# VectorE takes edge vectors and slot numbers from PSUM and forms the dot products in two halves

## The chip, the cores and the metric

The kernel runs on one core of one Trainium2 chip. The metric is device microseconds of that core for one execution. Instructions are told apart by their line in the kernel file (L780 and so on), and TensorE is PE, VectorE DVE, ScalarE ACT, GpSimd POOL in the profile.

## The reference

Two graph layers follow each other, each with a residual and a layer norm over 12,500 nodes of 160 floats (64 scalars, 32 vectors of three). 200,000 edges, sorted by their target node `dst`, carry `edge_attr_4` (one scalar `e0`, one vector `e1`) and an embedding of 8 (layer 0) or 16 (layer 1) numbers. Layer 1 reads, cut to its core:

```python
h = silu(edge_length_embedded @ fc_W1 / sqrt(16));  w = h @ fc_W2 / sqrt(64)   # 192 per edge; layer 0 has a second hidden layer, gelu
w_a, w_b, w_c, w_d = split(w, [64, 64, 32, 32])
ys0, ys1 = y0[edge_src], y1[edge_src]            # projected node rows, gathered
mid_a = w_a * ys0 * e0
mid_d = w_d * einsum('euc,ec->eu', ys1, e1) / sqrt(3)      # the dot product
mid_b = (w_b * ys0)[:, :, None] * e1[:, None, :]
mid_c = (w_c * e0)[:, :, None] * ys1
z0 = zeros.at[edge_dst].add(concat(mid_a, mid_d)); z1 = zeros.at[edge_dst].add(concat(mid_b, mid_c))
out = C_S * self_part + C_X * (z0 @ W_l2_0, z1 @ W_l2_1) * a
x = layernorm(x + out)
```

## The kernel before

The edges are cut into 196 groups of 8 tiles of 128 edges; a group's tiles go in four pairs q = 0 to 3. A first stage (up to about 110 us) projects all nodes and tests that the edges are laid out as the fast path needs. Then layer 0 and layer 1 run the same loop over the groups (`edge_pe`, `edge_dve`, `edge_act`, `edge_pool`, `edge_sp`), each engine with its own program in a fixed order, tied by counting semaphores. All buffers of a group's input are four deep (`UNROLL`), `w_ps` (PSUM banks 3 and 4) is two deep by q, and `prod` too.

Of group g, the engines do, in this order:

- GpSimd (L490) issues eight indirect DMAs, one for each tile, that gather the node rows into `gath`. It waits only for the slot numbers and for products of four groups earlier.
- TensorE, for q = 0 to 3: the edge weights of the next pair, `edge_weights` (128x384 matmuls into `w_ps[q % 2]`), then the scatter of pair q (8 passes of 128x64, `sel` against `prod`). After scatter 0 the projection of group g-1; after weights 2 and scatter 1, in layer 0 alone, the second hidden layer of g+1 (`h,weights`, 128x512); after scatter 2 the combination of g-1; after scatter 3 the first hidden layer of g+2 (`ea,weights`). Weights 0 of g+1 stand between scatter 2 and scatter 3 of g.
- VectorE, for q = 0 to 3: products of pair q (`pair_products`, three operations, L1000, L1003, L1006, which read `w_ps`); after q = 0 `prep` part 0 of g+1 (rel, slot_col, carry, a 128-element `sel` at L1114, place at L1118); after q = 1 `prep` part 1 (the 512-element `sel` at L1121, slots times edge vector); after q = 2 `gy` of g+1 (L987, gathered vectors times the edge vector, 768 elements); after q = 3 two additions into `dots` (L992, L995).
- ScalarE: evacuation of the aggregates of g-1, hidden layer 1 of g+1, `zrow` of g-1 (L655), hidden layer 2 of g+1 (layer 0), `zsum` of g-1 (L662).

Every fourth group also carries pieces of block work (a block is 256 finished nodes): `block_sums` and `block_moments` (L1025 to L1048), `block_base` (layer 0, L1064 and L1068), `block_invert` on VectorE; a square root, with a table load of its own, on ScalarE; in layer 0 transposes and matmuls for the next layer on TensorE. What orders the work is only this written order and the semaphores; there is no planner.

Of the kernel before, what the change touches and what calls it, by code (L numbers as in the profile page):

```python
# [27 lines left out]
ALU = mybir.AluOpType  # L28
# [3 lines left out]
P = 128  # L32
# [4 lines left out]
TILES = 8  # L37
# [23 lines left out]
DOTS = 3  # L61
# [98 lines left out]
TAIL = (Block(BLOCKS - 2, 1, (5, 4, 7)), Block(BLOCKS - 1, 2, (3, 0, 1)))  # L160
# [54 lines left out]
def turns(deep):  # L215

    order = ["l1", "h1"] + (["l2", "h2"] if deep else []) + ["gy", "gd1", "gd2"]
# [8 lines left out]
def build(nc, dram):  # L226
# [17 lines left out]
    with ExitStack() as ctx:  # L244
# [9 lines left out]
        w_ps = bank[3:5]  # L254

# [87 lines left out]
        for l in range(2):  # L343
            e = {n: sem(f"e{l}_{n}") for n in (
                "l1", "h1", "l2", "h2", "w", "prods", "scattered", "evac_b", "evac", "prep", "dots",
                "projected", "z", "combined", "zsum", "stored", "tick", "done",
                "turn", "g_gathered", "added", "acc_zeroed")}
            for n in ("loaded", "ea_in", "gathered"):
                e[n] = [sem(f"e{l}_{n}{b}") for b in range(UNROLL)]
# [143 lines left out]
        def edge_pool(pool, L):  # L493
            e = es[L.n]

            def body(g):
# [8 lines left out]
                for t in range(TILES):  # L505
                    gather_tile(gath[:, b, t, :], ints[:, b, t:t + 1], L.n, e["gathered"][b])
# [113 lines left out]
        def edge_act(act, L):  # L620
# [42 lines left out]

            def body(g):
# [4 lines left out]
                if g.has(-1):  # L669
                    zrows(g.plus(-1))  # L670
                if g.has(1) and L.deep:
                    hidden2(g.plus(1))
                if g.has(-1):
                    zsums(g.plus(-1))
# [15 lines left out]
            if L.deep:  # L690
                hidden2(G(None, 0))
            groups(act, body, LATE + 2)
# [73 lines left out]
        def _(act):  # L766
# [6 lines left out]
            scaled_rows(act)  # L773
            act.wait_ge(s["flag_set"], 1)
# [210 lines left out]
        def vector_times_y(rows, y):  # L985

            return nc.vector.tensor_tensor(  # L987
                gy[:, :, :].rearrange("p t (c u) -> p t c u", c=3), rows[:, :, 0:DV].rearrange("p t (c u) -> p t c u", c=3),
                y[:, :, 0:3].unsqueeze(3).to_broadcast([P, TILES, 3, MV]), ALU.mult)

        def sum_xy(out):
            return nc.vector.tensor_tensor(out, gy[:, :, 0:MV], gy[:, :, MV:2 * MV], ALU.add)  # L992

        def sum_z(out):
            return nc.vector.tensor_tensor(out, out, gy[:, :, 2 * MV:DV], ALU.add)  # L995
# [76 lines left out]
        def edge_dve(dve, L):  # L1072
            e = es[L.n]

            def prods(g, q):
                if q == 0:

                    dve.wait_ge(e["dots"], g.times(DOTS, DOTS))
# [7 lines left out]
            def prep(g, part):  # L1086
# [9 lines left out]
                if part == 0:  # L1096
# [4 lines left out]
                    if g.has(-UNROLL):  # L1101
# [11 lines left out]
                    own(1)  # L1113
                    step(nc.vector.tensor_tensor(  # L1114
                        sel[:, d, :, NB - 1, :], rel[:, :].unsqueeze(2).to_broadcast([P, TILES, SLOTS]),
                        c_(C_SLOT, SLOTS).unsqueeze(1).to_broadcast([P, TILES, SLOTS]), ALU.is_equal))
                    own(2)
                    step(nc.vector.tensor_scalar(place[:, b, :], c_(C_SLOT, P), slot_col[:, 0:1], None, ALU.is_equal))  # L1118
                else:
                    own(4)  # L1120
                    step(nc.vector.tensor_tensor(  # L1121
# [279 lines left out]
```

## Time and profile before

| | us |
|---|---|
| time, median of 3 runs | 4191.01 (4185.79 to 4197.40) |
| the profiled execution | 4187.39 |
| its span | 4185.5 |
| busy PE / DVE / ACT / POOL | 3984.1 / 2742.3 / 1677.5 / 3069.1 |
| gathers of layer 0, first to last start | 109 to 2106 |
| gathers of layer 1, first to last start | 2153 to 4146 |

A busy time is the sum of an engine's instructions. PE's matmuls overlap, so its busy time says that it nearly always had work, not that it ran at its peak. POOL's gap of 0.30 us ahead of each gather is counted as issue, not as busy. The stage boundaries come from the gathers' starts in the timeline.

### The profile page before, as it was taken

To read this page: it belongs to the slowest core of one execution; us is meant where nothing else is said; L and a number is where in the kernel's file an instruction comes from. 1 tells how busy PE (TensorE), PEld (TensorE's weight loads), DVE (VectorE), ACT (ScalarE), POOL (GpSimd) and SP (SyncE) were. 2 spreads that over 40 slices of the span, in tenths; PEclk is the share of its full clock that TensorE was granted. 3 is DMA by queue.
4 is the path that set the end of the run, shared out by engine and by line. 5 is a ranking of instruction groups with operands and counts; after the bars stand their busy time and mean duration, and the time that the engine had idled before them with its cause. 6 is when DMAs were issued, how large, how long until landed. Compare 5 with 4: busy or idle time off the path is not lost.

```text
span 4185.5 us, 87280 instructions
## 1 busy us (share of the span) xinstructions
PE 3984.1 (95%) x21614; PEld 2963.5 (71%) x21614; DVE 2742.3 (66%) x9405; ACT 1677.5 (40%) x4599; POOL 3069.1 (73%) x3154
## 2 busy tenths in 40 slices
PE   7899999999999999999979998999999999999997
PEld 4677777777777777777756776777776677777766
DVE  2576767677676767767646666666666666666665
ACT  6244444444444444444423333333333333333333
POOL 2777777777777777777747777777777777777774
PEclk9899999999999999999979899989899988998998
DMA  8533333333333333333323333333333333333333
GB/s 260 155 92 93 88 94 89 91 90 91 93 87 93 90 90 89 91 93 88 92 61 88 89 91 88 92 91 87 92 88 91 90 91 90 87 91 88 92 88 69
DMA packets 409765, 396.94 MB, mean 95 GB/s; under 512 B 187184, under 2 KB 346032, under 8 KB 409712
## 3 DMA queue, kind: packets, MB, share of 16 engines
q0 software_dynamic: 150528, 257.10, 26.6%
q1 hardware_dynamic: 231584, 112.64, 10.8%
q10 hardware_dynamic: 27600, 26.60, 1.9%
q8 instruction: 20, 0.33, 0.0%
q14 instruction: 33, 0.27, 0.0%
HBM read 331.60 MB, written 64.43 MB: 95 GB/s over the span
## 4 chain that ended last, share of the span: by engine, by line
PE 52%; POOL 29%; issue 12%; DMA 3%; DVE 1%; ACT 1%; POOLq 0%; ACTq 0%; SPq 0%; DVEq 0%
PE bank L780 52%; POOL gath L490 29%; DMA gath<-f,ints 2%; DMA ysb<-in_y 1%; DVE prod L1003 0%; ACT two L758 0%; DMA f<-two 0%; PE bank L802 0%; PE bank L803 0%; DVE prod L1000 0%; DVE prod L1006 0%; DMA xT<-in_xT 0%; DVE stats L1041 0%; ACT two L757 0%; SPq L366 0%
## 5 line engine op out<-in xcount | busy, mean ns | idle before, releaser
L490 POOL DMA_INDIRECT gath<-f,ints x3136 | 3036.0, 968 | 1004.3 <-issue 972.0
L780 PEld LDWEIGHTS bank<-sel,prod 128*128 128x128 f32 x12544 | 1716.7, 200 | 645.0 <-DVE prod L1006 196.9
L780 PE MATMUL bank<-sel,prod 128*128 128x64 f32 x12544 | 1662.8, 278 | 133.9 <-DVE prod L1006 113.6
L780 PE MATMUL bank<-weights,h 128*128 128x384 f32 x3136 | 1414.2, 534 | 0.0
L1000 DVE TENSOR_TENSOR prod<-bank,gath 128x256 f32<-128x256 f32 x1568 | 663.9, 423 | 825.0 <-PE bank L780 791.9
L780 PEld LDWEIGHTS bank<-weights,h 128*128 128x128 f32 x3136 | 519.7, 198 | 362.7 <-issue 245.3
L987 DVE TENSOR_TENSOR gy<-gath,ysb 128x768 f32<-128x768 f32 x392 | 375.8, 959 | 413.3 <-DMA gath<-f,ints 412.5
L662 ACT ACTIVATE zsum<-bank 128x161 f32<-128x161 f32 x392 | 120.0, 306 | 1128.3 <-PE bank L780 1111.0
L1003 DVE TENSOR_TENSOR prod<-bank,gath 128x192 f32<-128x192 f32 x1568 | 545.1, 348 | 0.0
L574 ACT ACTIVATE h<-bank 128x512 f32<-128x512 f32 x588 | 351.2, 597 | 434.1 <-PE bank L780 425.5
L780 PE MATMUL bank<-ea,weights 32*128 32x512 f32 x784 | 453.1, 658 | 8.3 <-DMA ea<-in_ea 4.9
L567 ACT ACTIVATE zA<-bank 64x128 f32<-64x128 f32 x1568 | 427.6, 273 | 23.4
L559 ACT ACTIVATE zB<-bank 96x128 f32<-96x128 f32 (+1 forms) x784 | 211.7, 270 | 403.6 <-PE bank L780 393.4
L1006 DVE TENSOR_TENSOR prod<-bank,dots 128x64 f32<-128x64 f32 x1568 | 336.6, 215 | 0.0
L655 ACT ACTIVATE zrow<-bank 128x161 f32<-128x161 f32 x392 | 119.9, 306 | 410.8 <-PE bank L780 409.7
L1121 DVE TENSOR_TENSOR sel<-sel,ysb 128x512 f32<-128x512 f32 x392 | 267.7, 683 | 0.0
L780 PEld LDWEIGHTS bank<-weights,zA 128*128 128x128 f32 x1568 | 235.4, 206 | 0.0
L780 PE MATMUL bank<-weights,zA 128*128 128x97 f32 (+1 forms) x1568 | 232.8, 274 | 0.0
L780 PE MATMUL bank<-weights,zB 128*128 128x161 f32 x784 | 212.7, 355 | 3.7 <-ACT zA L567 3.6
L780 PE MATMUL bank<-h,weights 128*128 128x512 f32 x392 | 213.5, 627 | 0.7 <-ACT h L574 0.7
L780 PE MATMUL bank<-zrow,place 128*128 128x161 f32 x784 | 197.0, 334 | 0.4 <-ACT zrow L655 0.4
L995 DVE TENSOR_TENSOR dots<-dots,gy 128x256 f32<-128x256 f32 x392 | 167.3, 427 | 13.4
(76 smaller groups left out, 2534.0 us busy)
## 6 DMA issues: line engine op xcount, KB each, us to landing
gath<-f,ints POOLq DMA_INDIRECT x3136
acc<-zsum SPq DMA_DIRECT2D x392, 80.5 KB
rows_in<-acc SPq DMA_DIRECT2D x98, 161.0 KB, 2.9
ea<-in_ea SPq DMA_DIRECT2D x196, 64.0 KB
rows_in<-in_x SPq DMA_DIRECT2D x14, 560.0 KB, 4.6
f<-two ACTq DMA_DIRECT2D x14, 560.0 KB, 5.1
base<-base SPq DMA_DIRECT2D x14, 560.0 KB
xT<-base SPq DMA_DIRECT2D x49, 160.0 KB, 3.0
```

The source lines that it names most:

```text
L490: nc.gpsimd.indirect_dma_start(g_out, None, f_dram[l][:, :], bass.IndirectOffsetOnAxis(ap=idx, axis=0)).then_inc(done, 16)
L559: last = nc.scalar.activation(by_tile(cols, zB[rows, :]), cols(aggB_ps[rows, :], c), ACT.Copy)
L567: last = nc.scalar.activation(by_tile(cols, out), cols(bank_a[rows, :], c), ACT.Copy)
L574: return nc.scalar.activation(out, ps[:, :], L.func, scale=fan_in ** -0.5)
L662: nc.scalar.activation(zsum[:, g.b, :], z_ps[:, 0:ZW], ACT.Copy).then_inc(e["zsum"], 1)
L780: return nc.tensor.matmul(out, lhsT, rhs, start=start, stop=stop)
L987: return nc.vector.tensor_tensor(gy[:, :, :].rearrange("p t (c u) -> p t c u", c=3), rows[:, :, 0:DV].rearrange("p t (c u) -> p t c u", c= ...
L995: return nc.vector.tensor_tensor(out, out, gy[:, :, 2 * MV:DV], ALU.add)
L1000: nc.vector.tensor_tensor(out[:, :, 0:P].rearrange("p h (k u) -> p h k u", k=2), w3[:, :, 0:P].rearrange("p h (k u) -> p h k u", k=2), row ...
L1003: nc.vector.tensor_tensor(out[:, :, P:P + DV].rearrange("p h (c u) -> p h c u", c=3), w3[:, :, P:P + MV].unsqueeze(2).to_broadcast([P, 2, ...
L1006: return nc.vector.tensor_tensor(out[:, :, P + DV:PN], w3[:, :, P + MV:WN], dot, ALU.mult)
L1121: step(nc.vector.tensor_tensor(sel[:, d, :, 0:NB - 1, :], sel[:, d, :, NB - 1, :].unsqueeze(2).to_broadcast([P, TILES, NB - 1, SLOTS]), ys ...
```

## The change

ScalarE copies each group's `ysb` (32 floats per partition) twice into PSUM, into spare columns of `w_ps[0]` and `w_ps[1]` (`y_into`), and once at the start the 16 slot numbers into both banks. VectorE's `gy`, and both `sel` operations, read these instead of SBUF. `gy` and the sum over the three components are made for four tiles at a time (`dot(g, 0)` after the products of q = 2, `dot(g, 1)` after those of q = 3), the sum by one `tensor_reduce` over a strided view instead of two additions. The gathers count on two semaphores, one for each half of a group. New waits keep VectorE and ScalarE out of a bank while TensorE writes it. Two tail blocks move to other banks. What is cut below is the general path, which this input doesn't take, and names.

```diff
@@ -58,7 +58,8 @@
 EA_ROWS = 32
 EPS = 1e-5
 PREP = 6
-DOTS = 3
+HALF = TILES // 2
+DOTS = 4
 SPAN_STEPS = 15
 PAIR = 2
 BLOCKS = NT // PAIR
@@ -252,6 +253,8 @@
         aggA_ps = [bank[0], bank[2]]
         aggB_ps, hid_ps, z_ps = bank[1], bank[5], bank[7]
         w_ps = bank[3:5]
+        y_ps = [ps[:, 2 * WN:2 * WN + 4 * TILES].rearrange("p (t c) -> p t c", c=4) for ps in w_ps]
+        slot_ps = [ps[:, 2 * WN + 4 * TILES:2 * WN + 4 * TILES + SLOTS] for ps in w_ps]
 
         row_ps, quad_ps = bank[3:5], [bank[0], bank[2]]
 
...
@@ -503,7 +506,7 @@
                     pool.wait_ge(e["prods"], g.times(PAIRS, -PAIRS * (UNROLL - 1)))
                     pool.sem_inc(e["tick"], 1)
                 for t in range(TILES):
-                    gather_tile(gath[:, b, t, :], ints[:, b, t:t + 1], L.n, e["gathered"][b])
+                    gather_tile(gath[:, b, t, :], ints[:, b, t:t + 1], L.n, e[f"gathered_half{t // HALF}"][b])
             groups(pool, body, 1)
 
         def edge_pool_general(pool, L):
@@ -661,6 +664,12 @@
                     act.wait_ge(e["stored"], g.times(16, -16 * (UNROLL - 1)))
                 nc.scalar.activation(zsum[:, g.b, :], z_ps[:, 0:ZW], ACT.Copy).then_inc(e["zsum"], 1)
 
+            def y_into(k, g, pairs):
+
+                act.wait_ge(e["loaded"][g.b], g.slot_count(32))
+                act.wait_ge(e["w"], g.times(PAIRS, pairs))
+                nc.scalar.activation(y_ps[k], ysb[:, g.b], ACT.Copy).then_inc(e["y"], 1)
+
             def body(g):
                 if g.has(-1):
                     evac(g.plus(-1))
@@ -668,8 +677,12 @@
                     hidden1(g.plus(1))
                 if g.has(-1):
                     zrows(g.plus(-1))
+                if g.has(1):
+                    y_into(0, g.plus(1), 3 - PAIRS)
                 if g.has(1) and L.deep:
                     hidden2(g.plus(1))
+                if g.has(1):
+                    y_into(1, g.plus(1), 4 - PAIRS)
                 if g.has(-1):
                     zsums(g.plus(-1))
                 if L.deep:
@@ -689,6 +702,7 @@
             hidden1(G(None, 0))
             if L.deep:
                 hidden2(G(None, 0))
+            y_into(0, G(None, 0), 1)
             groups(act, body, LATE + 2)
             last, before = G(None, GROUPS - 1), Block(BLOCKS - 3)
             evac(last)
@@ -771,6 +785,9 @@
             act.dma_start(wt[1][:, :], dram["w1"]).then_inc(s["weights_in1"], 16)
             act.wait_ge(s["attr_in"], 16)
             scaled_rows(act)
+            act.wait_ge(s["consts_in"], 16)
+            for slots in slot_ps:
+                nc.scalar.activation(slots, c_(C_SLOT, SLOTS), ACT.Copy)
             act.wait_ge(s["flag_set"], 1)
             for l in range(2):
                 choose(act, edge_act, edge_act_general, layers[l])
@@ -982,17 +999,19 @@
             choose(pe, edge_pe, edge_pe_general, layers[1])
 
 
-        def vector_times_y(rows, y):
+        def half_of(h):
+            return slice(h * HALF, (h + 1) * HALF)
+
+        def vector_times_y(rows, y, h):
 
             return nc.vector.tensor_tensor(
-                gy[:, :, :].rearrange("p t (c u) -> p t c u", c=3), rows[:, :, 0:DV].rearrange("p t (c u) -> p t c u", c=3),
-                y[:, :, 0:3].unsqueeze(3).to_broadcast([P, TILES, 3, MV]), ALU.mult)
-
-        def sum_xy(out):
-            return nc.vector.tensor_tensor(out, gy[:, :, 0:MV], gy[:, :, MV:2 * MV], ALU.add)
-
-        def sum_z(out):
-            return nc.vector.tensor_tensor(out, out, gy[:, :, 2 * MV:DV], ALU.add)
+                gy[:, half_of(h), :].rearrange("p t (c u) -> p t c u", c=3),
+                rows[:, half_of(h), 0:DV].rearrange("p t (c u) -> p t c u", c=3),
+                y[:, half_of(h), 0:3].unsqueeze(3).to_broadcast([P, HALF, 3, MV]), ALU.mult)
+
+        def sum_xyz(out, h):
+            return nc.vector.tensor_reduce(out[:, half_of(h), :], gy[:, half_of(h), :].rearrange("p t (c u) -> p t u c", c=3),
+                                           AXX, ALU.add)
 
         def pair_products(out, w, rows, dot):
 
@@ -1073,9 +1092,9 @@
             e = es[L.n]
 
             def prods(g, q):
-                if q == 0:
-
-                    dve.wait_ge(e["dots"], g.times(DOTS, DOTS))
+                if q % 2 == 0:
+
+                    dve.wait_ge(e["dots"], g.times(DOTS, q + 2))
                 dve.wait_ge(e["w"], g.times(PAIRS, q + 1))
                 if g.j is not None or g.c * PAIRS + q >= 2:
 
@@ -1111,26 +1130,38 @@
                     step(nc.vector.scalar_tensor_tensor(out=carry[:, b, 0:1], in0=window, scalar=c_(C_PART, 1),
                                                         in1=window_before, op0=ALU.subtract, op1=ALU.is_equal))
                     own(1)
+
+                    if g.has(-1):
+                        dve.wait_ge(e["w"], g.times(PAIRS, 2 - PAIRS))
+                    else:
+                        dve.wait_ge(e["y"], 1)
+                    slots = slot_ps[1 if g.has(-1) else 0]
                     step(nc.vector.tensor_tensor(
                         sel[:, d, :, NB - 1, :], rel[:, :].unsqueeze(2).to_broadcast([P, TILES, SLOTS]),
-                        c_(C_SLOT, SLOTS).unsqueeze(1).to_broadcast([P, TILES, SLOTS]), ALU.is_equal))
+                        slots.unsqueeze(1).to_broadcast([P, TILES, SLOTS]), ALU.is_equal))
                     own(2)
                     step(nc.vector.tensor_scalar(place[:, b, :], c_(C_SLOT, P), slot_col[:, 0:1], None, ALU.is_equal))
                 else:
                     own(4)
+                    if g.has(-1):
+                        dve.wait_ge(e["y"], g.times(2, 0))
                     step(nc.vector.tensor_tensor(
                         sel[:, d, :, 0:NB - 1, :],
                         sel[:, d, :, NB - 1, :].unsqueeze(2).to_broadcast([P, TILES, NB - 1, SLOTS]),
-                        ysb[:, b].unsqueeze(3).to_broadcast([P, TILES, NB - 1, SLOTS]), ALU.mult))
-
-            def dot(g, k):
-
-                if k == 0:
-                    dve.wait_ge(e["gathered"][g.b], g.slot_count(16 * TILES))
-                    vector_times_y(gath[:, g.b], ysb[:, g.b]).then_inc(e["dots"], 1)
-                else:
-                    dve.wait_ge(e["dots"], g.times(DOTS, k))
-                    (sum_xy if k == 1 else sum_z)(dots[:, g.b % 2]).then_inc(e["dots"], 1)
+                        y_ps[0].unsqueeze(3).to_broadcast([P, TILES, NB - 1, SLOTS]), ALU.mult))
+
+            def dot(g, h):
+
+                dve.wait_ge(e[f"gathered_half{h}"][g.b], g.slot_count(16 * HALF))
+                if g.has(-1) and h == 0:
+                    dve.wait_ge(e["y"], g.times(2, 1))
+                elif g.has(-1):
+
+                    dve.wait_ge(e["w"], g.times(PAIRS, 1))
+                y = y_ps[1 if g.has(-1) and h == 0 else 0]
+                vector_times_y(gath[:, g.b], y, h).then_inc(e["dots"], 1)
+                dve.wait_ge(e["dots"], g.times(DOTS, 2 * h + 1))
+                sum_xyz(dots[:, g.b % 2], h).then_inc(e["dots"], 1)
 
             def body(g):
                 after = g.plus(1)
@@ -1142,8 +1173,6 @@
                             prep(after, q)
                         else:
                             dot(after, q - 2)
-                        if q == 3:
-                            dot(after, 2)
                     if q == 1:
                         blk = block_at(g, LATE, 1)
                         if blk:
...
```

## Rows read from the trace of the kernel before

**Rows 1.** The windows view, two stretches: us, busy us of each engine (instructions), granted clock, DMA.

```profile
400.00:807.60 407.60, 406.32 (x2282) 299.66 (x2281) 285.15 (x971) 182.88 (x490) 309.94 (x321) 1.00 0.38 91
2300.00:2900.00 600.00, 567.42 (x3070) 428.92 (x3069) 398.21 (x1390) 219.48 (x607) 456.17 (x473) 0.92 0.38 90
```

**Rows 2.** The chain that ended last, shares, 600 to 800 us, then 2400 to 3900 us.

```profile
by line: PE bank L780 98.8%; PE bank L802 0.5%; PE bank L803 0.5%; issue 0.3%
...
by line: POOL gath L490 55.3%; issue 22.5%; PE bank L780 13.4%; DMA gath<-f,ints 3.8%; DMA ysb<-in_y 1.3%; DVE prod L1003 0.9%; DVE prod L1006 0.5%; DVE prod L1000 0.4%; SPq L366 0.3%; DVE stats L1041 0.3%; POOLq L130 0.2%; POOLq L503 0.2%;
```

**Rows 3.** The waits: who for whom, us in total, times, longest.

```profile
DVE gy L987 <- DMA gath<-f,ints: 412.5, 318, 12.9
```

**Rows 4.** Timeline, TensorE and VectorE, a plain group of layer 0: start, us taken.

```profile
701.55 0.42 DVE L1000 TENSOR_TENSOR prod<-bank,gath 128x256 f32<-128x256 f32 x1 [1.22 <-PE bank L780]
703.10 0.81 PE L780 MATMUL bank<-weights,h 128*128 128x384 f32 x2
703.75 1.00 PE L780 MATMUL bank<-sel,prod 128*128 128x64 f32 x8
703.95 0.42 DVE L1000 TENSOR_TENSOR prod<-bank,gath 128x256 f32<-128x256 f32 x1
704.55 0.22 DVE L1006 TENSOR_TENSOR prod<-bank,dots 128x64 f32<-128x64 f32 x1
705.19 0.81 PE L780 MATMUL bank<-weights,h 128*128 128x384 f32 x2
705.83 1.00 PE L780 MATMUL bank<-sel,prod 128*128 128x64 f32 x8
706.76 1.12 PE L780 MATMUL bank<-ea,weights 32*128 32x512 f32 x2
```

**Rows 5.** Groups by line and shape: count, busy us, mean ns, idle before.

```profile
L490 POOL DMA_INDIRECT gath<-f,ints x3136 | 3036.0, 968 | 1004.3 <-issue 972.0 <-DMA ysb<-in_y 30.2 <-DVE prod L1006 2.1
L987 DVE TENSOR_TENSOR gy<-gath,ysb 128x768 f32<-128x768 f32 x392 | 375.8, 959 | 413.3 <-DMA gath<-f,ints 412.5
L992 DVE TENSOR_TENSOR dots<-gy 128x256 f32<-128x256 f32 x392 | 163.2, 416 | 0.1
L567 ACT ACTIVATE zA<-bank 64x128 f32<-64x128 f32 x1568 | 427.6, 273 | 23.4
L579 ACT ACTIVATE std<-std 128x2 f32<-128x2 f32 x98 | 19.9, 203 | 17.1 <-DVE std L1048 16.0
L1251 DVE TENSOR_REDUCE worst<-gath 128x1 f32<-128x1568 f32 x4 | 7.0, 1783 | 0.1
```

**Rows 6.** Timeline, layer 1: a gather, and scatter three started late, behind VectorE.

```profile
2408.24 0.95 POOL L490 DMA_INDIRECT gath<-f,ints  x1 [0.30 <-issue]
2410.02 0.97 PEld L780 LDWEIGHTS bank<-sel,prod 128*128 128x128 f32 x8 [0.55 <-DVE prod L1006]
2411.05 1.12 PE L780 MATMUL bank<-ea,weights 32*128 32x512 f32 x2
```

**Rows 7.** Timeline, layer 0, group that carries block work on VectorE: base, then moments.

```profile
714.00 0.16 DVE L1064 COPY own_gain<-attr_b 128x2 f32 x1
714.70 0.41 DVE L1000 TENSOR_TENSOR prod<-bank,gath 128x256 f32<-128x256 f32 x1
716.22 0.55 DVE L1041 BATCH_NORM_STATS2 stats<-resid 128x6 f32<-128x160 f32 x2
717.22 1.12 PE L780 MATMUL bank<-ea,weights 32*128 32x512 f32 x2
717.45 0.42 DVE L1000 TENSOR_TENSOR prod<-bank,gath 128x256 f32<-128x256 f32 x1
719.02 1.00 PE L780 MATMUL bank<-sel,prod 128*128 128x64 f32 x8
```

**Rows 8.** Timeline, layer 0, group behind two ScalarE table loads: zrow copy, scatter two.

```profile
732.54 0.30 ACT L655 ACTIVATE zrow<-bank 128x161 f32<-128x161 f32 x1
734.65 1.00 PE L780 MATMUL bank<-sel,prod 128*128 128x64 f32 x8
```

More of the change, by code:

```diff
@@ L157, in reused @@
         return self.slot == 0 and (not isinstance(self.i, int) or self.i > 0)
-TAIL = (Block(BLOCKS - 2, 1, (5, 4, 7)), Block(BLOCKS - 1, 2, (3, 0, 1)))
+TAIL = (Block(BLOCKS - 2, 1, (5, 6, 7)), Block(BLOCKS - 1, 2, (2, 0, 1)))
 def block_at(g, lag, c):
@@ L215, in turns @@
 def turns(deep):
-    order = ["l1", "h1"] + (["l2", "h2"] if deep else []) + ["gy", "gd1", "gd2"]
+    order = ["l1", "h1"] + (["l2", "h2"] if deep else []) + ["gy0", "dots0", "gy1", "dots1"]
     for q in range(PAIRS):
@@ L345, in build @@
                 "l1", "h1", "l2", "h2", "w", "prods", "scattered", "evac_b", "evac", "prep", "dots",
-                "projected", "z", "combined", "zsum", "stored", "tick", "done",
+                "projected", "z", "combined", "zsum", "stored", "tick", "done", "y",
                 "turn", "g_gathered", "added", "acc_zeroed")}
-            for n in ("loaded", "ea_in", "gathered"):
+            for n in ("loaded", "ea_in", "gathered_half0", "gathered_half1"):
                 e[n] = [sem(f"e{l}_{n}{b}") for b in range(UNROLL)]
@@ L1165, in edge_dve @@
             prep(first, 1)
-            for k in range(DOTS):
-                dot(first, k)
+            for h in range(2):
+                dot(first, h)
             groups(dve, body, LATE + 2)
@@ L1190, in done @@
                     ins.then_inc(e["turn"], 1)
-                turn("gy")
-                dve.wait_ge(e["g_gathered"], i * (16 * TILES) + 16 * TILES)
-                done(vector_times_y(gath[:, 0], ysb[:, 0]))
-                turn("gd1")
-                done(sum_xy(dots[:, 0]))
-                turn("gd2")
-                done(sum_z(dots[:, 0]))
+                for h in range(2):
+                    turn(f"gy{h}")
+                    dve.wait_ge(e["g_gathered"], i * (16 * TILES) + 16 * TILES)
+                    done(vector_times_y(gath[:, 0], ysb[:, 0], h))
+                    turn(f"dots{h}")
+                    done(sum_xyz(dots[:, 0], h))
                 for q in range(PAIRS):
```

## The prediction

> **What bounds the kernel now.** I first split the run by stages with the windows, since the shares of the whole mix two layers. In layer 0 TensorE is busy 406.32 of 407.60 us, at the full granted clock of 1.00 (2.4 GHz); in layer 1 it is busy 567 of 600 at a clock of 0.92 [rows 1]. The chain of waits, read for one stretch of each layer, agrees: in layer 0 it stays on TensorE (98.8%), in layer 1 it lies on the gathers that GpSimd issues, 55.3% and the 22.5% of issue between them [rows 2]. So layer 0 is bound by TensorE's own instructions and layer 1 by GpSimd's rate. The waits add that VectorE's gy often waits for the gather's landing, 412.5 us in all [rows 3]: the gathers are just in time. The last count of a windows row is GpSimd's: 321 gathers in 407.6 us of layer 0, 1.27 us for one and 10.2 us for a group of eight; 473 in 600 us of layer 1, 10.15 us for a group [rows 1]. Both layers run at one pace, for two reasons.
>
> An undisturbed gather takes 0.95 us with 0.30 of issue ahead of it [rows 6], and the mean is 968 ns [rows 5]. Eight undisturbed ones make 10.0 us; the stretched ones add some 0.17 us to a group.
>
> **The change, on VectorE's duration.** Durations go by element count. L987 takes 959 ns for 768 elements, L992 416 for 256 [rows 5], which is 543/512 = 1.06 ns for an element and some 0.15 us fixed. Half of gy is then about 0.56 us, and as its successor waits for its end, 0.59 from start to start. The reduction reads 384 elements: L1251 has 1783 ns for 1568 contiguous ones [rows 5], 1.04 each with some 150 fixed, so 0.55 us, 0.47 to the next independent start. The strided view is not in the trace: from 0.45 to 0.85 us (double for each element), and I take 0.55, the nearest row. A PSUM operand costs nothing that shows: L1000, which reads `w_ps`, takes 0.42 us for 256 elements [rows 4], L992 with SBUF alone 0.416 [rows 5]. So the selects keep their durations (the large one 0.60 from start to start, by its 512 elements); the unknown is 0.02 us each to either side. Together VectorE gains 0.4 us a group, against an occupancy of 285 in 408 us: it has the room, if not the place.
>
> The Trainium skill (VectorE: DVE Perf Modes, the section on the TRN2 errata) puts a PSUM source at 62 cycles of 0.96 GHz more than an SBUF one, 65 ns. By it the half gy that stands on the path below, and in some groups a select, would cost 0.065 more, and layer 0 would lose about 15 to 25 us more. The trace has 0.42 against 0.416 for that step, and I go by the trace.
>
> **On ScalarE** two copies of 32 elements come in. L579 takes 203 ns for 2 elements, L567 273 for 128 [rows 5]: between 0.20 and 0.27, I take 0.23. That is 0.46 us a group on an engine busy 183 of 408 us [rows 1]. Behind each copy's wait stand hidden layer 2 and zsum, whose own inputs come later anyway, so nothing is late by the queue itself.
>
> **Where the waits land.** This decides. Take the plain group of layer 0 [rows 4]; engines see each other's ends 0.04 us later (weights end 703.91, products start 703.95).
>
> Second copy, gy and scatter 3. The copy into bank 4 waits for weights 3 (L780, 703.10, ends 703.91). Before, gy ran ahead of that moment and the products of q = 3 started at 703.95, ended at 704.77; scatter 3 came at 705.83: 1.06 us of room. Now, in VectorE's order, the first half of gy, its reduction and then the products stand behind the copy: copy 703.95 to 704.18, gy half 704.23, reduction 704.82, products 705.29, end 705.29 + 0.82 = 706.11. A scatter that VectorE holds up starts its weight load 0.05 us later and the next matmul follows 1.03 us behind that (2410.02 to 2411.05 in [rows 6]), so first hidden layer at 707.20 where it was 706.76: **+0.44 us for TensorE**, which had no slack.
>
> First copy and scatter 2. It waits for weights 2, which end where the products of q = 2 start (701.55). The 512-element select, until now in the idle time before them, comes behind: copy to 701.78, select 0.60 to 702.43, products end 703.25. Scatter 2 is at 703.75: hidden, 0.5 us of room.
>
> Second half, slot numbers. The second gy half waits for weights 0 of the next group (end 706.00) but VectorE comes free at 706.04 only; gy and reduction 1.06, products of q = 0 end at 707.92, scatter 0 is due above 1.0 us later. The small select waits for weights 1; it and place delay the products of q = 1 by 0.42, with 0.8 of room. Hidden. The first half no longer needs the last four gathers, which helps only where gathers are late.
>
> Groups with block work. In the second of four, block_base comes between reduction and products of q = 3: 0.70 us (714.00 to 714.70), and moments of 1.23 (716.22 to 717.45) before the next products [rows 7]. The same sum: scatter 3's follower goes from 717.22 to 718.36, +1.14; the products of the next q = 0 end at 720.31, where scatter 0, 719.02 before, is due at 720.16: +0.32 with the late start's surcharge. Third group: base without the gain copy, about 0.35: +0.78. Fourth: ScalarE comes out of two table loads, zrow is at 732.54, the first copy at 732.84, then select and invert (0.4); products 2 end near 735.0, scatter 2 was at 734.65 [rows 8]: +0.5. Its scatter 3 is then no later.
>
> Four groups: 0.44 + 1.46 + 0.78 + 0.5 = 3.2, 0.80 a group. The first 12 groups have no blocks, +0.44. Layer 0: 184 x 0.80 + 12 x 0.44 = **+152 us**. Four steps that are 0.03 us off each move this by 25; the reduction at its upper end, 0.3 us more, by 60; copy and reduction at their lower ends and no surcharge on the late weight load take 0.25 off a group, 50. So +95 to +215.
>
> Layer 1 has no hidden layer 2 (about 1 us: like hidden layer 1 it is one 512-column matmul, which takes 1.12 at 706.76 [rows 4]) and no TensorE block work (an estimate from what is left of the cycle, 0.6), so TensorE needs about 8.6 of 10.15 us. Here weights 3 follow scatter 1 at once; the first copy puts products 2 some 0.6 late, with moments and sums 2.3 in one group of four, 1.0 in another: (0.6 + 2.3 + 0.6 + 1.0)/4 = 1.1. That is 9.7 us, still under GpSimd's 10.0 to 10.15. So stalls are hidden as long as the clock is full. But the clock is at 0.92 [rows 1]: in the lowered level (1.2 GHz) TensorE falls behind by about 0.08 x 2 x 10.15 / 2 = 0.8 us a group, which the slack of 1.5 now swallows and 0.4 does not. Against it stand the stretched gathers: at best 0.15 a group back, -30 us. Bounds -30 and +90 ((9.7 + 0.8 - 10.15) = 0.35, x 196 = 69, and blocks); I take +20.
>
> Against the profiled execution's 4187.4 us (its span 4185.5 and 1.9 around it; the median of three, 4191.0, is 3.6 above): 4187 + 152 + 20 = 4359, and **4360** beside the median.
>
> **Rivals.** (a) **Faster: the port.** A VectorE operation with two SBUF inputs holds up a gather in its middle; the change takes the second away from gy, both selects and the sums. Every gather is at 0.95: 8 x 0.02 = 0.17 us a group, in both layers if the pace of layer 0 is really GpSimd's (its gathers are just in time [rows 3]): 392 x 0.17 = 67, 4187 - 67 = 4120, 4154 with layer 1 alone. It decides only if copy, half gy and reduction together stay under the 1.06 us of room before scatter 3; they come to 1.34. Against it: TensorE is busy 99.7% of layer 0 at full clock, so faster gathers buy nothing there. The Trainium skill (SBUF — State Buffer, the section on its two separate sides) says the same of the port, that it is an exclusive lock which a VectorE operation with two SBUF inputs takes against GpSimd; the 968 against 0.95 agrees in kind. Chance 0.08.
> (b) **The clock falls.** Layer 0 has held 1.00 because TensorE never paused. With pauses of 0.4 to 1.1 us it may do what layer 1 does; at a mean of 0.92 in both layers layer 0 gives 0.8 x 196 = 157 us more, 4516. For it: layer 1's clock. Against it: TensorE there idles 15% of a group, layer 0 then only 7%. Chance 0.14.
> (c) **Half of it hides.** The products of q = 3 and the blocks' pieces slip into room that I have counted away, and layer 1 gets its full 30: 4187 + 75 - 30 = 4232. Chance 0.11.
> (d) **No visible change:** stalls of layer 0 and gains cancel. Chance 0.03.
> (e) My forecast, 0.64.
>
> The range that leaves 2 in 10 out: 4245 to 4480. A change under 0.3% (13 us) can't be told from none. Faster 0.08, same 0.03, slower 0.89.
>
> **What would show it.** In the timeline of layer 0 each scatter 3 has idle PE weight loads of about 0.4 us put down to DVE prod, and the period of four groups is near 44 us, from 40.8. The products of q = 3 start 1.3 us behind the end of weights 3. The y copies take 0.2 us. GpSimd's gathers run ahead of use in layer 0 (gy's wait for DMA nearly gone), and the mean gather is near 0.95. Layer 1 has 10.0 to 10.4 us a group. It is wrong if TensorE still has no idle time in layer 0, if the strided reduction is far from 0.55 us, or if PE's clock in layer 0 leaves 1.00.

## The result

The changed kernel takes 4344.12 us (median, 4331.09 to 4345.69), the kernel before 4191.29 beside it: a ratio of 1.0363, 95% interval 1.0348 to 1.0378. The forecast was 4360, in a range of 4245 to 4480, and slower. The total is near by luck: it is the sum of two terms that both missed, one to each side.

The profiled execution has a span of 4343.9 us, 158.4 longer. The gathers' starts in the timeline cut it in stages: from the first gather of layer 0 to the first of layer 1 it was 2043.5 us and is 2237.9 (**+194**), from there to the last gather of layer 1 it was 1992.8 and is 1962.5 (**-30**); what stands before and after gives back the remaining 6. I had +152 and +20.

The windows view, first of the kernel before, then of the changed one: a stretch of layer 0 and one of layer 1 (us, busy us of PE, PEld, DVE, ACT, POOL with counts, granted clock, DMA share, GB/s). They answer to [rows 1].

```profile
400.00:2200.00 1800.00, 1768.24 (x9817) 1300.42 (x9815) 1229.15 (x4190) 789.66 (x2118) 1334.17 (x1379) 0.98 0.37 89
2400.00:3900.00 1500.00, 1424.31 (x7637) 1083.35 (x7637) 992.13 (x3453) 543.88 (x1505) 1141.08 (x1178) 0.91 0.38 90
```

```profile
400.00:2200.00 1800.00, 1740.98 (x9109) 1238.24 (x9108) 1180.07 (x4034) 798.92 (x2278) 1209.25 (x1279) 0.95 0.32 82
2400.00:3900.00 1500.00, 1390.56 (x7817) 1020.96 (x7816) 1077.51 (x3672) 607.61 (x1831) 1134.99 (x1199) 0.97 0.36 91
```

The last count is the gathers. (The first row of before runs some 100 us past its layer 0; its clock in layer 0 alone is the 1.00 of [rows 1].) In layer 1 the same 1500 us hold 1199 gathers where they held 1178, and the clock is 0.97 where it was 0.91. In layer 0 the clock has fallen to 0.95. In neither kernel do layer 1's gathers pause: in the waits of GpSimd for 2400 to 3900 us no gap ahead of a gather is longer than 0.3 us (us, times, longest; before, then changed).

```profile
POOL gath L490 <- issue: 352.3, 1156, 0.3
POOL gath L493 <- issue: 357.4, 1173, 0.3
```

The waits of the changed kernel (who for whom: us, times, longest) show the new ones; gy's wait for the gathers, 412.5 before [rows 3], is 112.4:

```profile
PEld bank L797 <- DVE prod L1025: 673.3, 804, 1.8
DVE sel L1148 <- ACT bank L671: 596.7, 382, 3.6
DVE gy L1007 <- ACT bank L671: 251.1, 202, 5.0
DVE gy L1007 <- DMA gath<-f,ints: 112.4, 101, 3.8
```

And its groups by line and shape, the counterpart of [rows 5]: the halves of gy, the strided reduction, the copies, and the gathers.

```profile
L493 POOL DMA_INDIRECT gath<-f,ints x3136 | 2969.8, 947 | 1234.5 <-issue 1003.2 <-DMA ysb<-in_y 149.3 <-DVE prod L1025 82.0
L1013 DVE TENSOR_REDUCE dots<-gy 128x128 f32<-128x384 f32 x784 | 465.5, 594 | 27.0
L1007 DVE TENSOR_TENSOR gy<-gath,bank 128x384 f32<-128x384 f32 x784 | 432.6, 552 | 444.5 <-ACT bank L671 251.1 <-DMA gath<-f,ints 112.4 <-PE bank L797 64.4
L671 ACT ACTIVATE bank<-ysb 128x32 f32<-128x32 f32 x782 | 157.4, 201 | 583.6 <-PE bank L797 576.3
```

**The plain group of layer 0**, to be laid beside [rows 4]. Timeline of the changed kernel, ScalarE, VectorE and TensorE (start, us taken, idle before):

```profile
661.21 0.20 ACT L671 ACTIVATE bank<-ysb 128x32 f32<-128x32 f32 x1 [0.78 <-PE bank L797]
661.44 0.69 DVE L1148 TENSOR_TENSOR sel<-sel,bank 128x512 f32<-128x512 f32 x1 [1.59 <-ACT bank L671]
662.04 0.42 DVE L1019 TENSOR_TENSOR prod<-bank,gath 128x256 f32<-128x256 f32 x1
662.76 0.81 PE L797 MATMUL bank<-weights,h 128*128 128x384 f32 x2
663.60 0.20 ACT L671 ACTIVATE bank<-ysb 128x32 f32<-128x32 f32 x1
663.84 0.56 DVE L1007 TENSOR_TENSOR gy<-gath,bank 128x384 f32<-128x384 f32 x1 [0.98 <-ACT bank L671]
664.43 0.59 DVE L1013 TENSOR_REDUCE dots<-gy 128x128 f32<-128x384 f32 x1
664.94 0.41 DVE L1019 TENSOR_TENSOR prod<-bank,gath 128x256 f32<-128x256 f32 x1
665.80 1.10 PE L797 MATMUL bank<-sel,prod 128*128 128x64 f32 x8
666.84 1.12 PE L797 MATMUL bank<-ea,weights 32*128 32x512 f32 x2
```

Weights 3 start at 662.76, and VectorE waits idle until the second copy is done. Counted from there, gy's half starts at +1.08 (forecast +1.13), the products of q = 3 at +2.18 (forecast +2.19), the first hidden layer at +4.08, where it stood at +3.66 [rows 4]: 0.42 us of TensorE's time, forecast 0.44.

**Four groups**, by the starts of the first hidden layer. Timeline of TensorE, changed kernel:

```profile
646.67 1.12 PE L797 MATMUL bank<-ea,weights 32*128 32x512 f32 x2
656.56 1.12 PE L797 MATMUL bank<-ea,weights 32*128 32x512 f32 x2
...
678.40 1.12 PE L797 MATMUL bank<-ea,weights 32*128 32x512 f32 x2
689.84 1.12 PE L797 MATMUL bank<-ea,weights 32*128 32x512 f32 x2
```

With 666.84 from the fence above the steps are 9.89, 10.28, 11.56 and 11.44 us; before they were 9.99, 9.86, 10.46 and 10.46. The sum, 43.17, is 2.4 us above the 40.76 of before: 0.60 us a group. That is the stall by itself, for this cycle ran at full clock and the next did not (windows, changed kernel):

```profile
646.67:689.84 43.17, 41.74 (x229) 29.48 (x229) 29.55 (x102) 19.91 (x58) 29.74 (x32) 1.00 0.32 81
689.84:737.80 47.96, 46.52 (x230) 33.12 (x229) 29.50 (x103) 20.13 (x58) 30.29 (x33) 0.89 0.30 77
```

The same work takes 4.8 us more in the second, at a clock of 0.89. Over layer 0 the 18 cycles of four without a drop have a mean of 10.80 us a group and all 43 one of 11.27; the kernel before has 10.19 in all of its cycles, at full clock. So layer 0 loses 0.61 us a group by stalls and 0.47 by the clock (a drop lowers it from 2.4 to 1.2 GHz). Over the 172 groups of these cycles that is 105 and 81 us. Of the +194 the other 8 fall behind group 187. The first 16 groups take 170 us in both kernels: the plain ones among them go from 9.47 to 10.02 us, and a slower start before makes up for it.

### The profile page after: what moved, and what is told of

The parts are those of the page before. It is cut to its first block, busy times and chain, and to the rows that moved or that the text cites. A ratio compares the mean times of both kernels' runs of the same rounds, so it can differ in the third digit from the quotient of the medians.

```text
span 4343.9 us, 89832 instructions
## 1 busy us (share of the span) xinstructions
PE 4044.6 (93%) x21614; PEld 2903.5 (67%) x21614; DVE 2878.3 (66%) x9797; ACT 1834.1 (42%) x5383; POOL 3002.9 (69%) x3154
## 4 chain that ended last, share of the span: by engine, by line
PE 53%; POOL 20%; issue 12%; DVE 9%; DMA 3%; ACT 2%; DVEq 1%; POOLq 0%; ACTq 0%; SPq 0%
PE bank L797 53%; POOL gath L493 20%; DVE gy L1007 3%; DVE prod L1019 2%; DMA gath<-f,ints 2%; DVE prod L1022 2%; DVE prod L1025 1%; ACT bank L671 1%; DVE base L1087 0%; ACT two L772 0%; DVE dots L1013 0%; DMA f<-two 0%; PE bank L819 0%; PE bank L820 0%; DMA xT<-in_xT 0%
## 5 line engine op out<-in xcount | busy, mean ns | idle before, releaser
L493 POOL DMA_INDIRECT gath<-f,ints x3136 | 2969.8, 947 | 1234.5 <-issue 1003.2
L797 PEld LDWEIGHTS bank<-sel,prod 128*128 128x128 f32 x12544 | 1662.7, 198 | 869.4 <-DVE prod L1025 586.6
L797 PE MATMUL bank<-sel,prod 128*128 128x64 f32 x12544 | 1684.1, 279 | 231.1 <-DVE prod L1025 209.4
L1007 DVE TENSOR_TENSOR gy<-gath,bank 128x384 f32<-128x384 f32 x784 | 432.6, 552 | 444.5 <-ACT bank L671 251.1
L1148 DVE TENSOR_TENSOR sel<-sel,bank 128x512 f32<-128x512 f32 x392 | 269.5, 688 | 610.4 <-ACT bank L671 596.7
L1019 DVE TENSOR_TENSOR prod<-bank,gath 128x256 f32<-128x256 f32 x1568 | 654.3, 417 | 16.2 <-PE bank L797 5.1
L1013 DVE TENSOR_REDUCE dots<-gy 128x128 f32<-128x384 f32 x784 | 465.5, 594 | 27.0
L671 ACT ACTIVATE bank<-ysb 128x32 f32<-128x32 f32 x782 | 157.4, 201 | 583.6 <-PE bank L797 576.3
L1139 DVE TENSOR_TENSOR sel<-rel,bank 128x128 f32<-128x128 f32 x392 | 112.1, 286 | 201.3 <-PE bank L797 184.6
```

Source lines behind the costliest of these rows:

```text
L493: nc.gpsimd.indirect_dma_start(g_out, None, f_dram[l][:, :], bass.IndirectOffsetOnAxis(ap=idx, axis=0)).then_inc(done, 16)
L671: nc.scalar.activation(y_ps[k], ysb[:, g.b], ACT.Copy).then_inc(e["y"], 1)
L797: return nc.tensor.matmul(out, lhsT, rhs, start=start, stop=stop)
L1007: return nc.vector.tensor_tensor(gy[:, half_of(h), :].rearrange("p t (c u) -> p t c u", c=3), rows[:, half_of(h), 0:DV].rearrange("p t (c ...
L1013: return nc.vector.tensor_reduce(out[:, half_of(h), :], gy[:, half_of(h), :].rearrange("p t (c u) -> p t u c", c=3), AXX, ALU.add)
L1019: nc.vector.tensor_tensor(out[:, :, 0:P].rearrange("p h (k u) -> p h k u", k=2), w3[:, :, 0:P].rearrange("p h (k u) -> p h k u", k=2), row ...
```

## The experiments

Theory W: layer 0 is slower because VectorE's first half waits for the copy behind weights 3; rival O: it is the added work on VectorE. Theory P: layer 1 is faster because VectorE's operations no longer have two SBUF inputs while GpSimd issues; rival H: it is the halves. "Full clock" is the mean of the cycles of four groups without a drop, groups 16 to 187; layer 1 is the mean over the same groups, and a gather the mean over both layers.

| kernel | time, us | ratio to before, 95% | layer 0, us a group (full clock) | layer 1 | gather, ns |
|---|---|---|---|---|---|
| before | 4188 to 4191 | 1 | 10.19 (10.19) | 10.19 | 968 |
| changed | 4344.1 | 1.0363 (1.0348 to 1.0378) | 11.27 (10.80) | 10.02 | 947 |
| halves alone | 4194.0 | 1.0013 (1.0004 to 1.0023) | 10.19 (10.19) | 10.23 | 972 |
| first half from SBUF | 4247.8 | 1.0146 (1.0129 to 1.0163) | 10.66 (10.46) | 10.05 | 954 |
| waits, SBUF reads | 4390.7 | 1.0492 (1.0467 to 1.0517) | 11.20 (10.80) | 10.29 | 978 |
| one copy, early | 4238.3 | 1.0123 (1.0104 to 1.0142) | 10.69 (10.47) | 10.01 | 947 |
| both halves early | 4169.8 | 0.9957 (0.9944 to 0.9971) | 10.33 (10.33) | 10.02 | 947 |
| select behind products | 4146.7 | 0.9903 (0.9888 to 0.9918) | 10.20 (10.20) | 10.04 | 947 |
| whole gy | 4285.2 | 1.0219 (1.0197 to 1.0240) | 10.79 (10.54) | 10.08 | 955 |
| layer 1 only | 4151.0 | 0.9913 (0.9898 to 0.9928) | 10.19 (10.19) | 9.96 | 958 |

In the last row the gathers are at 969 ns in layer 0 and 947 in layer 1. Its 9.96 is taken, like the column, from TensorE's starts; the gathers' own starts over the same groups give 10.01. The diffs are cut to what matters, and `...` stands for what is left out.

**Halves alone.** The changed kernel without `y_into`, the slot copies and their waits:

```diff
-                if g.has(1):
-                    y_into(0, g.plus(1), 3 - PAIRS)
...
-                if g.has(1):
-                    y_into(1, g.plus(1), 4 - PAIRS)
...
-                        y_ps[0].unsqueeze(3).to_broadcast(...)
+                        ysb[:, b].unsqueeze(3).to_broadcast(...)
...
-                y = y_ps[1 if g.has(-1) and h == 0 else 0]
+                y = ysb[:, g.b]
```

> The halves and the reductions alone: no copies into PSUM, edge vectors and slot numbers read from SBUF, none of the waits that the copies brought. W: layer 0 at 10.2 to 10.35 us a group (TensorE-bound as before the change). O: above 11.0. For layer 1, P: gathers stretched by gy and the selects, mean 955 to 968 ns, 10.08 to 10.17 us a group, time 4175 to 4205. Rival H (the halves made layer 1 faster): 10.01 us a group in layer 1, time near 4160.

Measured: 10.19 us a group and a full clock in layer 0. Halving and the strided reduction cost nothing where no copy stands ahead of them, so O falls. Layer 1 gained nothing, so H falls: it is at 10.23 us a group and the mean gather at 972 ns, both even a little above the 10.08 to 10.17 and 955 to 968 that P had. The time is 0.13% above the kernel before.

**First half from SBUF.** The second copy is gone and with it the wait of the half that runs ahead of products 3; the first copy and the wait for weights 0 stay:

```diff
-                if g.has(1):
-                    y_into(1, g.plus(1), 4 - PAIRS)
...
-                if g.has(-1) and h == 0:
-                    dve.wait_ge(e["y"], g.times(2, 1))
-                elif g.has(-1):
+                if g.has(-1) and h == 1:
                     dve.wait_ge(e["w"], g.times(PAIRS, 1))
-                y = y_ps[1 if g.has(-1) and h == 0 else 0]
+                y = ysb[:, g.b] if h == 0 else y_ps[0]
```

> The changed kernel, but the first half of gy reads the edge vectors from SBUF, so it needs no wait for weights 3, and the second copy of ScalarE into bank 4 is gone. Theory W (the loss of layer 0 is the wait of the first half for the copy behind weights 3): layer 0 goes from 11.24 us a group to 10.3 to 10.5, its clock back to 1.00, time 4160 to 4210. Rival O (the loss is the added work on VectorE: halves and reductions): layer 0 stays above 11.0, time 4310 to 4345. Theory P (the gain of layer 1 is the shared port) has some gathers stretched again, mean 950 to 960 ns.

Measured: 4248, between the two expectations. 96 of the 153 us are back: 0.34 us a group of stall and 0.27 of clock in layer 0, less some 12 us in layer 1, whose mean gather is at 955 ns again, as P has it. W holds for the larger part and is not the whole: 0.27 us a group of stall stay, and they stand in two of four groups (steps of 10.27, 9.86, 10.46 and 11.25 us), behind the table loads and behind the moments. The plain group's 0.42 is gone to the last hundredth (9.86 as before), which pins that stall on this wait.

**Waits, SBUF reads.** Copies and waits of the changed kernel, with VectorE reading `ysb` and the constants:

```diff
-                        slots.unsqueeze(1).to_broadcast([P, TILES, SLOTS]), ALU.is_equal))
+                        c_(C_SLOT, SLOTS).unsqueeze(1).to_broadcast([P, TILES, SLOTS]), ALU.is_equal))
...
-                        y_ps[0].unsqueeze(3).to_broadcast([P, TILES, NB - 1, SLOTS]), ALU.mult))
+                        ysb[:, b].unsqueeze(3).to_broadcast([P, TILES, NB - 1, SLOTS]), ALU.mult))
...
-                y = y_ps[1 if g.has(-1) and h == 0 else 0]
+                y = ysb[:, g.b]
```

> The changed kernel with all its copies and waits, but VectorE reads the edge vectors and slot numbers from SBUF as before. P: layer 1 loses most of its gain, gathers at a mean of 955 to 968 ns, 10.08 to 10.17 us a group; layer 0 stays at 11.2 (W), time 4355 to 4380. H: as the changed kernel in both layers, 4344.

Measured: layer 0 at full clock is the changed kernel's, 10.80: what is read there doesn't matter, the waits do. Layer 1 goes from 10.02 to 10.29, more than the whole gain, and the gathers to 978 ns: P holds, for this kernel and the changed one differ in nothing but what VectorE reads. Gathers and layer 1 came out above their expected ranges, and with them the time, by 11 us. Its group by line, beside the 552 ns from PSUM above, and the gathers:

```profile
L1007 DVE TENSOR_TENSOR gy<-gath,ysb 128x384 f32<-128x384 f32 x784 | 437.7, 558 | 465.3 <-ACT bank L671 258.1 <-DMA gath<-f,ints 125.1 <-PE bank L797 67.0
L493 POOL DMA_INDIRECT gath<-f,ints x3136 | 3067.9, 978 | 1171.6 <-issue 993.0 <-DMA ysb<-in_y 120.6 <-DVE prod L1025 58.0
```

The kernel before shows one collision in full (timeline, layer 1):

```profile
2621.69 0.95 DVE L987 TENSOR_TENSOR gy<-gath,ysb 128x768 f32<-128x768 f32 x1
2621.73 1.74 POOL L490 DMA_INDIRECT gath<-f,ints  x1 [0.30 <-issue]
```

gy, with two SBUF inputs, starts 0.04 us ahead of the gather, and the gather takes 1.74 us and not 0.95: it ends 0.83 behind gy's end. The Trainium skill (SBUF — State Buffer, the section Who interferes with whom) says that a VectorE instruction with two SBUF inputs contends with a GpSimd instruction that reads SBUF, and that one with at most one does not, outside its two-port modes; the pair of 978 and 947 ns agrees.

**One copy, early.** The first half reads bank 3 right behind products 2, where the first copy already lies, and TensorE's weights 0, which write that bank, wait for it. All reads stay in PSUM, the second copy goes:

```diff
+                if q == 0 and g.has(-1):
+                    pe.wait_ge(e["dots"], g.times(DOTS, 1))
...
-                y = y_ps[1 if g.has(-1) and h == 0 else 0]
+                y = y_ps[0]
```

> The changed kernel, but the first half of gy reads the first copy (bank 3) ahead of weights 3, TensorE's next weights 0 wait for that half, and the second copy is gone. All reads stay in PSUM. W and P: layer 0 at 10.3 to 10.5 us a group at full clock, layer 1 at 10.01, gathers at 947 ns, time 4150 to 4180, under the kernel before. O: time 4310 or more. If the new wait of TensorE costs, layer 0 is above 10.6.

Measured: 4238, layer 0 as with the first half from SBUF and layer 1 at 10.01. The steps of four are 10.27, 9.86, 10.46 and 11.31, so the new wait of TensorE costs at most 0.06 us in one group of four (11.31 for 11.25). The expectation of 10.3 to 10.5 was met at full clock (10.47) and missed with the drops (10.69), which I had not expected, so the time was 58 us above its range.

**Both halves early.** What was left pointed at the second half, which waits for weights 0 ahead of the moments. Here it reads the second copy, in bank 4, right behind products 3; these wait for that copy, and weights 1 of the next group for the half:

```diff
+                if q == PAIRS - 1 and g.has(1):
+                    dve.wait_ge(e["y"], g.times(2, 3))
...
+                if q < 2 and g.has(-1):
+                    pe.wait_ge(e["dots"], g.times(DOTS, 2 * q + 1))
...
-                y = y_ps[1 if g.has(-1) and h == 0 else 0]
+                y = y_ps[1 if g.has(-1) and h == 1 else 0]
```

> As the kernel with one early copy, and a second copy again, for the second half: products 3 wait for it, the second half of gy reads bank 4 right behind them and not bank 3 behind weights 0, and weights 1 of the next group wait for that half. Theory W2 (what is left of the loss of layer 0, 0.28 us a group at full clock, is the second half's wait for weights 0 ahead of moments): the group behind moments goes from 11.3 to 10.5, the layer to 10.2 to 10.35, its clock to 1.00, time 4150 to 4185. Rival S (it is the large select that waits for the first copy and delays products 2): nothing changes against the early copy, 4230 to 4245.

Measured: 4169.8, as W2 had it. The group behind the moments goes from 11.31 to 10.63 us, and the clock stays full through the layer. Left is the group behind the table loads, 10.30 for 9.99, and 0.17 behind the moments. The starts of the first hidden layer in its timeline (steps 10.46, 10.63 and 10.30):

```profile
501.22 1.12 PE L797 MATMUL bank<-ea,weights 32*128 32x512 f32 x2
511.68 1.12 PE L797 MATMUL bank<-ea,weights 32*128 32x512 f32 x2
522.31 1.12 PE L797 MATMUL bank<-ea,weights 32*128 32x512 f32 x2
532.61 1.12 PE L797 MATMUL bank<-ea,weights 32*128 32x512 f32 x2
```

**Select behind products.** In addition the 512-element select moves behind products 2, which now wait for the first copy themselves, and ScalarE makes this copy ahead of zrow:

```diff
+                if g.has(1):
+                    y_into(0, g.plus(1), 3 - PAIRS)
                 if g.has(-1):
                     zrows(g.plus(-1))
-                if g.has(1):
-                    y_into(0, g.plus(1), 3 - PAIRS)
...
+                if q >= 2 and g.has(1):
+                    dve.wait_ge(e["y"], g.times(2, q))
...
-                        if q < 2:
-                            prep(after, q)
-                        else:
-                            dot(after, q - 2)
+                        if q == 0:
+                            prep(after, 0)
+                        if q == 2:
+                            prep(after, 1)
+                        if q >= 2:
+                            dot(after, q - 2)
```

> As the kernel before it, with the large select behind products 2 and the first copy ahead of zrow on ScalarE, so that table loads no longer delay TensorE. W2 with S: layer 0 at 10.19 to 10.25, clock 1.00, layer 1 at 10.01, time 4130 to 4165, faster than the kernel before. If VectorE's occupancy sets the rest, layer 0 is above 10.4.

Measured: 4146.7, 1.0% under the kernel before. Layer 0 has 10.20 for 10.19 before, with both copies still on ScalarE and halves and reductions still on VectorE: none of this work costs anything there, only the order did. Which of the two moves took the last 0.13 us a group off was not taken apart. The windows, 400 to 1200 us and 2400 to 3900 us:

```profile
400.00:1200.00 800.00, 798.21 (x4475) 588.38 (x4475) 583.98 (x1983) 381.72 (x1116) 602.95 (x638) 1.00 0.36 92
2400.00:3900.00 1500.00, 1430.66 (x7785) 1069.65 (x7784) 1060.29 (x3660) 601.60 (x1831) 1135.44 (x1197) 0.93 0.36 91
```

**Whole gy.** The changed kernel with the halves undone: gy of 768 elements behind the second copy, two additions with SBUF inputs behind products 3:

```diff
-DOTS = 4
+DOTS = 3
...
                             dot(after, q - 2)
+                        if q == 3:
+                            dot(after, 2)
...
-                y = y_ps[1 if g.has(-1) and h == 0 else 0]
+                    y = y_ps[1 if g.has(-1) else 0]
...
+                    a, b = (gy[:, :, 0:MV], gy[:, :, MV:2 * MV]) if k == 1 else (out, gy[:, :, 2 * MV:DV])
+                    nc.vector.tensor_tensor(out, a, b, ALU.add).then_inc(e["dots"], 1)
```

> The changed kernel without the halves: PSUM reads, copies and waits stay, but gy is one instruction behind the second copy and the sum is two additions behind products 3 and after, as before. W: products 3 start 1.2 us behind the end of weights 3 where the changed kernel has 1.3, so layer 0 at full clock is 0.1 to 0.2 us a group better at most, 10.6 to 10.8; P: the additions read two SBUF operands and stretch gathers, mean 950 to 962 ns, layer 1 at 10.03 to 10.15. Time 4320 to 4365. O (halves cost) would have 4250 or less.

Measured: 4285.2, 35 us under the lower end of the expectation. Layer 0 at full clock is 10.54, 0.26 better than with halves where I had 0.1 to 0.2, and the clock drops cost 0.24 and not 0.47. So the wait for the second copy costs 0.35 us a group at full clock without the halves, and the halves make it 0.61: dearer, not its cause. I put that down to the reduction, which they draw ahead of products 3, and in the group with moments to the second half as well; that is argued from the written order. Layer 1 was as expected, 10.08, with gathers at 955 ns: the additions alone bring back over a third of the stretching (8 of 21 ns).

**Layer 1 only.** Copies, waits and PSUM reads in layer 1, SBUF reads without waits in layer 0:

```diff
-                if g.has(1):
+                if g.has(1) and not L.deep:
                     y_into(0, g.plus(1), 3 - PAIRS)
...
-                y = y_ps[1 if g.has(-1) and h == 0 else 0]
+                y = ysb[:, g.b] if L.deep else y_ps[1 if g.has(-1) and h == 0 else 0]
```

> The change in layer 1 alone; layer 0 reads SBUF and has neither copies nor their waits, but keeps the halves. W and P: layer 0 at 10.19 us a group at full clock, layer 1 at 10.02 with gathers at 947 ns, time 4150 to 4165, 0.7% under the kernel before. If the gain of layer 1 hung on layer 0's state (its clock, its lead), it stays at 4190.

Measured: 4151.0, in the expected range, 0.9% under the kernel before, and with layer 1's gathers at 947 ns. The gain of layer 1 does not hang on layer 0. The windows again, for layer 0 and layer 1:

```profile
400.00:1200.00 800.00, 797.22 (x4476) 587.98 (x4476) 593.41 (x1980) 360.39 (x967) 608.62 (x629) 1.00 0.36 91
2400.00:3900.00 1500.00, 1396.34 (x7842) 1027.91 (x7840) 1083.65 (x3693) 618.72 (x1851) 1134.77 (x1200) 0.97 0.36 92
```

## Why the prediction was right, and where it was not

- **What bounds each layer** held. TensorE had no slack in layer 0: with gathers at 946 ns there the kernel with the select behind products has 10.20 us a group for 10.19. Layer 1 goes at GpSimd's pace: its gathers never pause, and 8 times 0.947 us with 0.305 of issue is its 10.02.
- **The plain group** held step by step: 0.42 us for 0.44 forecast. (The weight load of scatter 3 is idle for 0.77 us, not the 0.4 that was named as a sign; the matmuls behind it lose the 0.42.) The wait for the copy behind weights 3 is shown as its cause by the kernel that removes it alone (9.86 us, as before).
- **Durations**: half gy 0.55 for 0.56, copy 0.201 for 0.23, the strided reduction 0.594 for 0.55. The PSUM operand costs nothing: 552 ns for 384 elements from PSUM, 558 from SBUF. The Trainium skill (VectorE: DVE Perf Modes, the section on the TRN2 errata) puts a PSUM source at 120 cycles and an SBUF one at 58 besides the elements; by an estimate from these figures the half would take 65 ns more. The measurement decides, and the forecast went by the trace too.
- **The groups with block work**: the steps of second and third lost 1.10 and 0.98, 2.08 together. The forecast has 1.14 for the first of these steps and, with the 0.32 that falls into the next, 1.10 for the other: 2.24.
- **The fourth group failed: +0.5 forecast, -0.10 measured.** Scatter 2 came only 0.1 us late there. The first copy starts 0.19 behind zrow's start and not behind its end. And the group had a stall of its own before, which the forecast did not count: scatter 0 started 1.03 us behind weights 1, in the changed kernel 0.75. I read that as a wait for ScalarE's evacuation (zB) between its table loads, which ends 0.18 us ahead of it; that wait now lies under the delay. Timeline, the kernel before, then the changed one, whose last three lines are to be laid beside [rows 8]:

```profile
728.74 0.91 PE L780 MATMUL bank<-weights,h 128*128 128x384 f32 x2
729.05 0.54 ACT L559 ACTIVATE zB<-bank 96x128 f32<-96x128 f32 x2
729.77 1.10 PE L780 MATMUL bank<-sel,prod 128*128 128x64 f32 x8
```

```profile
647.45 0.54 ACT L562 ACTIVATE zB<-bank 96x128 f32<-96x128 f32 x2
647.72 0.91 PE L797 MATMUL bank<-weights,h 128*128 128x384 f32 x2
648.47 1.00 PE L797 MATMUL bank<-sel,prod 128*128 128x64 f32 x8
650.93 0.30 ACT L658 ACTIVATE zrow<-bank 128x161 f32<-128x161 f32 x1
651.12 0.21 ACT L671 ACTIVATE bank<-ysb 128x32 f32<-128x32 f32 x1
653.23 1.10 PE L797 MATMUL bank<-sel,prod 128*128 128x64 f32 x8
```

  With it the stall term was forecast at 0.80 us a group and measured at 0.61: over the 172 groups with blocks that were measured, 138 us forecast, 105 measured.
- **Layer 0's clock**: held at 1.00 in the forecast; rival (b), with a chance of 0.14, had it fall to 0.92 and cost 157 us. It fell to 0.95 and cost 81 over the same 172 groups. The prediction names this itself as a sign of being wrong, a clock in layer 0 that leaves 1.00. The objection to the rival, that TensorE would idle only 7% there, did not protect the forecast: it idles 3.3% (1740.98 busy of 1800 us). Nor does layer 1 before idle 15%, as that objection has it, but 5% (567.42 of 600 [rows 1]): the 15% compares its time with an estimate at full clock. So rival and forecast were both half right, and 194 us stand where I had 152.
- **Layer 1: +20 forecast, -30 measured.** This step failed in its sign. I kept TensorE's clock at 0.92 and charged the time that it falls behind. The clock rose to 0.97, which by the same working is 0.3 us a group and not 0.8 (an estimate: 9.7 + 0.3 = 10.0), so GpSimd stayed the bound, and the gathers' whole 0.17 us a group came through: the value that I had named as the best end. The 9.7 itself is not confirmed: the cycles at full clock have a mean of 9.73, but in the kernel before they have 9.86, where I had put TensorE's own time at 8.6, so they hold waiting for gathers too. The forecast also has the gathers' gain in two sizes, 0.17 and 0.15 us a group; its 968 and 950 ns give 0.14, and 968 and 947 ns the 0.17 measured.
- Two errors of 40 to 50 us in opposite directions left the total 16 us from the forecast. That is luck, and the range was right by its width, not by its terms.
- **Rival (a), the port**, was right on its mechanism in layer 1 and wrong as a forecast of the sign, for the reason given: the copy, half gy and reduction came to 1.34 us (663.60 to 664.94) against 1.06 of room.

## What to carry to other kernels

Where an operand is copied to a bank that a matmul also writes, and the kernel keeps the two apart by semaphores as this one does, the copy starts behind that matmul: count the chain copy, consumer, and everything that the in-order engine has behind it, against the room before the next matmul that needs it. Put a consumer ahead of that point, and let the matmul that overwrites the bank wait for it, if that matmul comes late enough; the same reads then cost nothing in the layer that TensorE bounds (10.20 us a group for 10.19, and 4344 us became 4147). An optimization of one stage's bound (gathers in layer 1) can as well stay in that stage alone (4151 us), if the other is bound by the engine that it delays.

## What the runs showed of the hardware

- **Gathers go at the pace of the layer without ever waiting.** Before, layer 0's gathers had a mean of 969 ns and no wait to speak of, though TensorE set the pace; I had read that as a second bound. With the same 10.19 to 10.20 us a group they are at 969 ns (layer 1 only) or 946 (select behind products), and there GpSimd gets ahead and now and then waits for buffers. Before, the collisions slowed it just to TensorE's pace. That this settles by itself, by GpSimd running into VectorE's operations as it gets ahead, is my reading; no run tried it.
- **The clock fell with pauses, and idle share alone does not tell it.** In layer 0 pauses worth 0.14 us a group left it at 1.00 (both halves early), 0.27 and 0.28 cost another 0.20 to 0.21 (first half from SBUF; one copy, early), 0.35 cost 0.24 (whole gy), 0.61 cost 0.47 (changed). The longest of these pauses between matmuls is 1.0 us (changed kernel, 400 to 2000 us). In layer 1 TensorE idles more than before, 7.3% for 5.0 (1390.56 and 1424.31 busy of 1500 us), yet its clock went from 0.91 to 0.97. Its pauses are shorter now: from 2400 to 3900 us before, 63 of 66 pauses above 0.3 us last over 1 us, in the changed kernel 36 of 129. That the pieces' length is the cause is argued from the timelines and was not tried by itself.
- **A copy of 32 floats by ScalarE from SBUF into PSUM takes 201 ns**, as much as an activation of 2 elements in SBUF (203, [rows 5]).
